# First QKV products among the normalised tiles, and shared expert weights loaded during the last attention stage

**Profiler page.** One profiled execution on the slowest core, in us unless ns is written; L12 is line 12 of the kernel. 1 busy time (PEld: TensorE's weight loads), 2 busy tenths in 40 slices (PEclk: granted clock), 3 DMA queues, 4 the chain that ended last, 5 costly groups with the idle time before them and its releaser, 6 DMA issues.

```text
span 2872.0 us, 32933 instructions; the slowest of 8 cores (2802.7 to 2872.0 us)
## 1 busy us (share of the span) xinstructions
PE 2166.8 (75%) x10882; PEld 1014.3 (35%) x10882; DVE 899.0 (31%) x1469; ACT 727.6 (25%) x1004; POOL 815.1 (28%) x865
## 2 busy tenths in 40 slices
PE   1335979699796432999999397787787887879887
PEld 1222434244342010444444143343343433434333
DVE  3555026456367730000001021111111111115667
ACT  3442126356364620110111011111111110122332
POOL 0000145153343620000011265454554544520000
PEclk9999989699797555999999699899998999989998
DMA  9976967476571029411027779999999999988997
GB/s 245 293 247 166 147 126 130 104 128 107 127 127 49 3 50 200 90 73 65 39 85 149 182 147 189 202 187 195 193 190 197 188 190 193 190 173 289 330 335 300
DMA packets 140498, 475.43 MB, mean 166 GB/s; under 512 B 58544, under 2 KB 67504, under 8 KB 100784
## 3 DMA queue, kind: packets, MB, share of 16 engines
q0 software_dynamic: 92176, 278.42, 53.0%
q1 hardware_dynamic: 48160, 194.90, 20.2%
HBM read 1144.69 MB, written 118.10 MB: 440 GB/s over the span
## 4 chain that ended last, share of the span: by engine, by line
PE 41%; DMA 33%; DVE 8%; another core or an unknown queue 7%; issue 6%; ACT 3%; DVEq 1%; POOL 1%; SPq 1%; ACTq 0%; POOLq 0%
DMA y_scr<-y_b,pair_i 17%; PE pb L625 14%; PE pb L736 8%; PE pb L755 8%; DMA ys_b<-ysh_scr 5%; PE pb L804 5%; DMA x_tm<-xs 3%; DMA slot<-wex,widx_i 2%; DMA x_tm<-x 2%; DMA xn_st<-xT_scr 2%; PE pb L777 2%; PE pb L690 2%; DVE st_bn L1015 1%; DVE kr_b L1169 1%
## 5 line engine op out<-in xcount | busy, mean ns | idle before, releaser
L525 POOL DMA_INDIRECT slot<-wex,widx_i x384 | 382.9, 997 | 589.5 <-PE pb L804 349.5
L625 PE MATMUL pb<-xn_st,wbuf 128*128 128x512 bf16 x2048 | 469.8, 385 | 46.6 <-DMA xn_st<-xT_scr 43.8
L804 PE MATMUL pb<-slot,hT 128*128 128x512 bf16 x1536 | 377.6, 404 | 166.3 <-DVE y_b L1229 161.3
L777 PE MATMUL pb<-slot,xgT 128*128 128x512 bf16 x1536 | 353.5, 383 | 65.9 <-DMA slot<-wex,widx_i 57.9
L625 PEld LDWEIGHTS pb<-xn_st,wbuf 128*128 128x128 bf16 x2048 | 201.4, 99 | 300.3 <-issue 70.1
L804 PEld LDWEIGHTS pb<-slot,hT 128*128 128x128 bf16 x1536 | 153.0, 103 | 370.1 <-issue 227.3
L736 PE MATMUL pb<-xT_sh,slot 128*128 128x512 bf16 x1024 | 224.5, 382 | 78.3 <-DMA xT_sh<-xT_scr 78.3
L836 PE MATMUL pb<-slot,at_c 128*128 128x512 bf16 x1024 | 235.5, 393 | 33.7 <-ACT at_c L968 29.5
L777 PEld LDWEIGHTS pb<-slot,xgT 128*128 128x128 bf16 x1536 | 148.7, 99 | 241.6 <-issue 76.5
L755 PE MATMUL pb<-slot,hT_sh 128*128 128x512 bf16 x1024 | 221.8, 379 | 3.0 <-ACT hT_sh L952 3.0
L602 PE MATMUL pb<-id_sb,xn_tm 128*128 128x128 bf16 x512 | 59.7, 309 | 174.7 <-ACT xn_tm L865 174.7
(11 more groups left out here) (138 smaller groups left out, 2339.1 us busy)
## 6 DMA issues: line engine op xcount, KB each, us to landing
wbuf<-wq POOLq DMA_DIRECT2D x64, 512.0 KB, 6.0
y_b<-y_scr SPq DMA_DIRECT2D x32, 1024.0 KB, 29.3
x_tm<-xs SPq DMA_DIRECT2D x16, 1024.0 KB, 9.9
xT_scr<-xT_st SPq DMA_DIRECT2D x32, 512.0 KB, 4.8
x_tm<-x SPq DMA_DIRECT2D x16, 1024.0 KB, 7.9
wbuf<-wk POOLq DMA_DIRECT2D x32, 512.0 KB, 6.1
wbuf<-wv POOLq DMA_DIRECT2D x32, 512.0 KB, 5.8
slot<-wex POOLq DMA_DIRECT2D x16, 1024.0 KB
```

The lines of the kernel that those rows point to most:

```text
L525: g.indirect_dma_start(out=slot[e][:, c * 4096:(c + 1) * 4096], out_offset=None, in_=wex_d, element_offset=c * 128 * 4096, in_offset=bass. ...
L625: mm = t.matmul(pb[j % 2][:, 0:ST], wbuf[j % 3][:, kc * 128:(kc + 1) * 128], bass.AP(xn_st, kc * 128, [[KCN * ST, 128], [HID, 4], [1, 128] ...
L777: mm = t.matmul(pb[2 + b % 2 * 4 + hf][:, 0:512], xgT[b % 2][:, kc * 128:(kc + 1) * 128], slot[e][:, o:o + 512], start=(kc == 0), stop=(kc ...
L804: mm = t.matmul(pb[4 + n % 2][:, 0:512], hT[b % 2][:, dc * 128:(dc + 1) * 128], slot[e][:, w:w + 512], start=(dc == 0), stop=(dc == DCN - 1))
```

**Timings so far.**

| what | value |
|---|---|
| time, median of 3 | 2885.39 us (2878.49 to 2965.82) |
| profiled execution, its own time | 2873.07 us |
| profiled span of the slowest core | 2872.0 us (cores: 2802.7 to 2872.0) |
| busy share of the span | PE 75%, PEld 35%, DVE 31%, ACT 25%, POOL 28% |
| chain that ended last, by engine | PE 41%, DMA 33%, DVE 8%, another core or an unknown queue 7%, issue 6%, ACT 3% |
| DMA | 475.43 MB, mean 166 GB/s |

**Reference program.**

```python
x = hidden                                   # (2, 8192, 2048), f32
xn = layernorm(x)
q, k, v = xn @ Wq.T + bq, xn @ Wk.T + bk, xn @ Wv.T + bv   # 16, 8, 8 heads of 128
q, k = rope(q), rope(k)
def feat(u):                                 # per token and head
    p = (u / max(norm(u), 1e-6)) @ R.T       # 128 -> 64
    return concat(sin(p), cos(p)) / sqrt(128)
kv  = einsum('bhsf,bhsd->bsfd', feat(k), v)  # sum over the heads of one token
s   = einsum('bhsf,bsfd->bhsd', feat(q), kv).reshape(b, s, 2048) @ Wo.T + bo
probs = softmax(xn @ W_router)               # 16 routed experts, top 2
shared = sum of 2 experts: gelu(xn @ up) @ down       # 2048 -> 1024 -> 2048
routed = sum of the top 2: p_e * (gelu(xn @ up_e) @ down_e)
out = x + s * silu(shared + routed)
```

**Modification.**

- Normalisation takes the 16 tiles of `x` first and those of `xs` second; the token-major store `xtm` and the logits go with the second half.
- From the seventh tile on (`LEAD = 6`), each tile is followed on PE by one QKV product of stage 0 and on ScalarE by the eviction of the product before; `xn_st` for stage 0 is loaded when the first four tiles are stored. 26 of the 32 products lie there, 6 behind it. The rank matmuls come behind those six on PE. The QKV buffers get addresses of their own beside the normalisation's.
- The buffers of the attention stages are laid out anew. GpSimd issues 7 chunks of the first shared expert in the last rotation, 7 more chunks at its end, and the last 2 (chunks 2 and 3 of the second expert) when the last transpose of the core is done.
- The 32 slot scatters stand in the second rotation, two per step; the loads of `xT_sh` stand ahead of the last attention store.

```diff
@@ -45,6 +45,7 @@
     STG = ST // 16
     SGC = ST // 16
     NOC = H + HKV + HKV
+    LEAD = 6
 
     nc = bass.Bass("TRN2", target_bir_lowering=False)
 
@@ -115,30 +116,34 @@
     pair_f = sbuf("pair_f", [128, NBLK], F32)
     half_f = sbuf("half_f", [128, NBLK], F32)
 
+    c2 = ExitStack()
+    xn_st = sbuf("xn_st", [128, KCN * ST], BF16, c2)
+    wbuf = [sbuf(f"wbuf{i}", [128, 2048], BF16, c2) for i in range(3)]
+    q_f = [sbuf("q_f0", [128, H * ST], BF16, c2)]
+    k_f = [sbuf("k_f0", [128, HKV * ST], BF16, c2)]
+    v_gf = [sbuf("v_gf0", [128, HKV * ST], BF16, c2)]
+
     c1 = ExitStack()
     x_tm = [sbuf(f"x_tm{i}", [128, HID], F32, c1) for i in range(3)]
     xn_tm = [sbuf(f"xn_tm{i}", [128, HID], BF16, c1) for i in range(2)]
     xT_st = [sbuf(f"xT_st{i}", [128, HID], BF16, c1) for i in range(2)]
     c1.close()
 
-    c2 = ExitStack()
+    q_f.append(sbuf("q_f1", [128, H * ST], BF16, c2))
+    k_f.append(sbuf("k_f1", [128, HKV * ST], BF16, c2))
+    v_gf.append(sbuf("v_gf1", [128, HKV * ST], BF16, c2))
+    rn_b = [sbuf(f"rn_b{i}", [128, ST], F32, c2) for i in range(4)]
+    kr_b = [sbuf(f"kr_b{i}", [128, ST], F32, c2) for i in range(2)]
+    rrA = [sbuf(f"rrA{i}", [128, ST], F32, c2) for i in range(8)]
+    qr_b = [sbuf(f"qr_b{i}", [128, ST], BF16, c2) for i in range(8)]
+    sq_b = [sbuf(f"sq_b{i}", [128, ST], BF16, c2) for i in range(8)]
+    cos_sb = sbuf("cos_sb", [128, TC], BF16, c2)
+    sin_sb = sbuf("sin_sb", [128, TC], BF16, c2)
     fq = sbuf("fq", [128, STG * 256], BF16, c2)
     fk = sbuf("fk", [128, STG * 128], BF16, c2)
     attn_st = sbuf("attn_st", [128, H * ST], BF16, c2)
...
     v16_b = [sbuf(f"v16_b{i}", [128, 128], BF16, c2) for i in range(2)]
     am_b = [sbuf(f"am_b{i}", [128, 256], BF16, c2) for i in range(2)]
...
     st_bn = [sbuf(f"st_bn{i}", [128, 24], F32, c2) for i in range(2)]
     st_mv = [sbuf(f"st_mv{i}", [128, 2], F32, c2) for i in range(2)]
     st_sd = [sbuf(f"st_sd{i}", [128, 1], F32, c2) for i in range(2)]
@@ -295,16 +300,21 @@
             y.dma_start(out=dst[:], in_=src).then_inc(d_const_sp, 16)
 
         def ln_store(G):
-            if G < NG:
+            if G >= NG:
                 y.wait_ge(a_nrm, G + 1)
-                y.dma_start(out=xtm_dram[G * 128:(G + 1) * 128, :],
+                y.dma_start(out=xtm_dram[(G - NG) * 128:(G - NG + 1) * 128, :],
                             in_=xn_tm[G % 2][:]).then_inc(d_tm[G % 2], 16)
             y.wait_ge(v_ev, G + 1)
             y.wait_ge(a_ev, G + 1)
-            y.dma_start(out=xT_dram[G], in_=xT_st[G % 2][:]).then_inc(d_xT[G % 2], 16)
+            y.dma_start(out=xT_dram[(G + NG) % NT], in_=xT_st[G % 2][:]).then_inc(d_xT[G % 2], 16)
+
+        def xn_load(st):
+            ap = bass.AP(xT_dram.tensor, (NG + st * 4) * 128 * HID,
+                         [[HID, 128], [128 * HID, 4], [1, HID]])
+            y.dma_start(out=xn_st[:], in_=ap).then_inc(d_xn_in, 16)
 
         for G in range(NT):
-            src = xs_d if G < NG else x_d
+            src = x_d if G < NG else xs_d
             g = G % NG
             if G >= 3:
                 y.wait_ge(a_nrm, G - 2)
@@ -313,6 +323,10 @@
                         in_=src[g * 128:(g + 1) * 128, :]).then_inc(d_x[G % 3], 16)
             if G >= 2:
                 ln_store(G - 2)
+            if G == LEAD:
+                y.wait_ge(d_xT[0], 16 * 2)
+                y.wait_ge(d_xT[1], 16 * 2)
+                xn_load(0)
         ln_store(NT - 2)
         ln_store(NT - 1)
 
@@ -328,24 +342,10 @@
 
         y.wait_ge(d_xT[0], 16 * NG)
         y.wait_ge(d_xT[1], 16 * NG)
-        for st in range(NST):
-            if st >= 1:
-                y.wait_ge(p_qkv, st * NOC)
-            ap = bass.AP(xT_dram.tensor, (NG + st * 4) * 128 * HID,
-                         [[HID, 128], [128 * HID, 4], [1, HID]])
-            y.dma_start(out=xn_st[:], in_=ap).then_inc(d_xn_in, 16)
-            if st >= 1:
-                att_store(st - 1)
-        att_store(NST - 1)
-
-        y.wait_ge(d_slot, 16 * 32)
-        y.dma_start(out=pair_i[:], in_=bass.AP(slot_dram.tensor, 0,
-                                              [[16, 128], [128 * 16, NBLK], [1, 1]]),
-                    allow_slow_non_contiguous=True).then_inc(d_tokix, 16)
-
-        y.wait_ge(d_att, 16 * NST)
-        y.wait_ge(p_av, NST * STG)
-
+        for st in range(1, NST):
+            y.wait_ge(p_qkv, st * NOC)
+            xn_load(st)
+            att_store(st - 1)
         def xsh_load(st):
             if st >= 2:
                 y.wait_ge(p_shu, (st - 1) * 16)
@@ -353,8 +353,19 @@
                          [[HID, 128], [128 * HID, 4], [1, HID]])
             y.dma_start(out=xT_sh[st % 2][:], in_=ap).then_inc(d_xsh[st % 2], 16)
 
+        y.wait_ge(p_phi, NST * NHEADS)
+        y.wait_ge(p_nsq, NST * NHEADS)
+        y.wait_ge(g_cos, NST * NHEADS)
+        y.wait_ge(v_rsin, NST * NHEADS)
         xsh_load(0)
+        y.wait_ge(p_sc, NST * STG)
         xsh_load(1)
+        att_store(NST - 1)
+        y.wait_ge(d_slot, 16 * 32)
+        y.dma_start(out=pair_i[:], in_=bass.AP(slot_dram.tensor, 0,
+                                               [[16, 128], [128 * 16, NBLK], [1, 1]]),
+                    allow_slow_non_contiguous=True).then_inc(d_tokix, 16)
+
         for T in range(NG):
             if T % 4 == 0 and 2 <= T // 4 + 1 < NST:
                 xsh_load(T // 4 + 1)
@@ -450,6 +461,23 @@
             g.tensor_mul(qr_b[k % 8][:], src,
                          cos_sb[:, st * ST:(st + 1) * ST]).then_inc(g_cos, 1)
 
+        def slot_scatter(q):
+            if q == 0:
+                g.wait_ge(v_idx, 3)
+                g.wait_ge(d_zero, 16)
+                g.wait_ge(d_const_sp, 16 * 11)
+            for k, pos in ((0, pos1_i), (1, pos2_i)):
+                g.indirect_dma_start(
+                    out=slot_dram, in_=tok_sb[:, k * 256 + q * 16:k * 256 + (q + 1) * 16],
+                    in_offset=None,
+                    out_offset=bass.IndirectOffsetOnAxis(ap=pos[:, q:q + 1], axis=0)
+                ).then_inc(d_slot, 16)
+
+        def sh_load(e, c):
+            r = (e * 8 + c) * 128
+            g.dma_start(out=slot[e][:, c * 4096:(c + 1) * 4096],
+                        in_=wex_d[r:r + 128, :]).then_inc(d_ex[e][c], 16)
+
         for j in range(NOC):
             w_load(0, j)
         for st in range(NST):
@@ -468,27 +496,30 @@
                         for j in qkv_of(gi, i):
                             if j + 3 < NOC:
                                 w_load(st + 1, j + 3)
-
-        g.wait_ge(v_idx, 3)
-        g.wait_ge(d_zero, 16)
-        g.wait_ge(d_const_sp, 16 * 11)
-        for q in range(NG):
-            for k, pos in ((0, pos1_i), (1, pos2_i)):
-                g.indirect_dma_start(
-                    out=slot_dram, in_=tok_sb[:, k * 256 + q * 16:k * 256 + (q + 1) * 16],
-                    in_offset=None,
-                    out_offset=bass.IndirectOffsetOnAxis(ap=pos[:, q:q + 1], axis=0)
-                ).then_inc(d_slot, 16)
-        g.wait_ge(d_slot, 16 * 32)
-
-        g.wait_ge(d_att, 16 * NST)
-        g.wait_ge(p_av, NST * STG)
-        g.wait_ge(a_av, NST * STG)
-        for c in range(8):
-            for e in range(2):
-                r = (e * 8 + c) * 128
-                g.dma_start(out=slot[e][:, c * 4096:(c + 1) * 4096],
-                            in_=wex_d[r:r + 128, :]).then_inc(d_ex[e][c], 16)
+                    if st == 1 and 1 <= gi <= 4:
+                        slot_scatter((gi - 1) * GH + i)
+                    if st == NST - 1 and 1 <= gi <= 2 and k - GH < 7:
+                        if k == GH:
+                            g.wait_ge(p_qkv, NST * NOC)
+                            g.wait_ge(p_pq, st * NHEADS)
+                            g.wait_ge(g_cos, st * NHEADS)
+                            g.wait_ge(p_vt, st * STG)
+                        sh_load(0, k - GH)
+
+        g.wait_ge(g_cos, NST * NHEADS)
+        g.wait_ge(p_pq, NST * NHEADS)
+        g.wait_ge(p_nsq, NST * NHEADS)
+        sh_load(1, 0)
+        sh_load(1, 1)
+        sh_load(0, 7)
+        g.wait_ge(p_phi, NST * NHEADS)
+        g.wait_ge(v_arg, NST * NHEADS)
+        g.wait_ge(a_sin, NST * NHEADS)
+        for c in range(4, 8):
+            sh_load(1, c)
+        g.wait_ge(p_vt, NST * STG)
+        sh_load(1, 2)
+        sh_load(1, 3)
 
         def gather(b):
             if b >= 3:
@@ -580,38 +611,18 @@
         t.wait_ge(d_const_sp, 16 * 11)
 
         def logits(G):
+            g = G - NG
             t.wait_ge(v_ev, G + 1)
             t.wait_ge(a_ev, G + 1)
-            if G == 0:
+            if g == 0:
                 t.wait_ge(d_const_pool, 80)
-            if G >= 2:
-                t.wait_ge(v_lg, G - 1)
+            if g >= 2:
+                t.wait_ge(v_lg, g - 1)
             for kc in range(KCN):
-                mm = t.matmul(pb[4 + G % 2][:, 0:16], xT_st[G % 2][:, kc * 128:(kc + 1) * 128],
 ```

(78 more changed lines are left out.)

**Predicted.** The prediction took the shared weight load to be all on the path before the shared experts, and normalisation to become DMA-bound. From 2885 us it took 75 for the gap and 35 for the front: 2775 us, range 2740 to 2825.

**Effect.** New time over old: 0.9711, so faster.

| what | before | changed |
|---|---|---|
| median of the undisturbed executions | about 2885 us | about 2802 us |
| ratio of fast executions | 1 | 0.9711, 95% interval 0.9659 to 0.9764 |
| profiled execution, span of the slowest core | 2873.07, 2872.0 us | 2801.17, 2800.1 us |
| spans of the cores | 2802.7 to 2872.0 | 2753.4 to 2800.1 |

The kernel became 2.9% faster, 83 us (2887 us, the median of all executions of before, x 0.0289; by the interval 68 to 98 us). Between the two profiled executions it is 72 us. Some executions of both kernels run with a lowered clock on one die (up to 2966 and 2977 us); the ratio leaves them out.

A forecast was written before the change was run, and what follows sets the result against it.

The forecast's parts named there:

- the gap ahead of the shared experts: Between last attention core and first shared matmul: load of 16 shared weight chunks is all on the path; 75 us gained.
- the front: Normalisation and first QKV stage: 26 of 32 products move forward, normalisation becomes DMA-bound, rotation starts near 350 us; 35 us gained.
- nearly all the gap goes: Before the shared experts: 14 chunks issued early, some 100 us of room for 80 us of transfers; 75 us gained.
- the bare routing chain: After normalisation: six products (about 23 us), rank matmuls and rest of routing, formerly hidden, precede first rotation; about 50 us.
- nothing, or a few us: Second rotation: the 32 slot scatters move there, where GpSimd is busy 69 of 180 us; hardly any effect on time.
- The routed blocks, forecast unchanged: After the shared experts: they keep their instructions and should keep their time.
- The risk that was named: Normalisation slowed beyond the moved products' worth, routing chain bare, early loads delaying last rotation: about 2900 us; over 2% slower 0.02.

**Why the prediction was right, and where its sum was off.**

The prediction was 2775 us (2740 to 2825) as 75 us from the gap ahead of the shared experts and 35 us from the front. It came out at about 2802 us: 83 us gained instead of 110. Direction and both mechanisms hold, and the gap is the larger part, as forecast. Stretch by stretch, each taken at its latest core, the two traces differ by 72 us in all: front 32, gap 51, last attention stage 17, and against them second stage 8, routed blocks 16 and last part 5. The last four had no term of their own; that they cancel down to 12 us is luck and not reckoning.

**Main cause of the gain: the shared weights are there when attention ends.** Before, PE stood 78 us on the slowest core for transfers issued only after the last attention core. With weights, x tiles and the store put back behind attention in the old order, the time from the core to the first down product grew from 84 to 133 us in the mean of the cores, and the kernel had a ratio to before of 0.984 instead of 0.971. With the weights alone put back, behind the store, it was 125 us. So 41 of the 49 us are the weights, and 8 the x tiles. The wait that the trace of before names, for the x tiles (78.3 us on that core), was the last to end, not the cause: with the x tiles loaded ahead PE still waited 54 us and more for the first four chunks.

**The step that was mis-sized: "nearly all the gap goes", 75 us.** On the slowest cores PE's 78.3 us of waiting became 4.6 us and then 22.2 us more, so 52 us were gained. The forecast counted the chunks and the free transfer time (80 us of work, 100 us of room) and took no account of what else must cross the same transfer engines just then. The last attention store, 8 us when alone, took 40 us among the early chunks and the second load of x tiles, and ScalarE had to wait for it since its output lies over the store's source. The chunks are what slows it: with the x tile load alone beside it, it took 12 to 15 us. Nor was the room used up, since the DMA engines of the slowest core stood nearly still for 25 us (share 0.04) between the seventh chunk and the eighth.

With the first eight activations freed of that wait, the time from the core to the first down product fell from 85 to 62 us and PE's 22 us wait was gone: this one term is 22 of the 23 us missing at that place. With all 16 chunks issued right behind the last core, together with the store, the same cost shows at full size: the store took 116 us and the gain of the whole change was nearly gone (ratio 0.996).

The Trainium skill, page "DMA: Bandwidth & Descriptors", section "Queues, rings and completion order", says that a DMA engine takes turns, packet by packet, between the queues that have work for it, so a transfer in a second queue is not behind the first but shares with it. The trace agrees as far as it goes: the store landed in 116 us while 16 chunks of 1 MB were under way, in 40 where only the later of the early chunks were, in 8 alone. That it is turn-taking between the queues, and not the memory behind them, was not tried by itself.

**The front: 35 us forecast, 27 measured.** Normalisation was forecast to end near 300 us and did so at 294 (median), since the added weight transfers fill the DMA engines (0.98). The rotation was to start near 350. PE's first matmul of it came at 344, but VectorE, whose routing chain stands before its part of the rotation, started at 360 in the median of the cores, 23 us earlier than before.

Off was the bare routing chain: it was put at 50 us behind the last tile and took 65 on the slowest core (294 to 359 us). The 23 us counted for six products and the 25 us that the chain behind the rank matmuls took before make 48. Measured are 28 us up to the rank matmuls, since the six products wait for weights, and 37 behind them: the same VectorE operations take 36.5 us instead of 24.6, because GpSimd now does its first rotation operations beside them and four small ones last until GpSimd is done (5.8 us for one that took 0.2). With the products put back behind normalisation this part took 24.7 us again on every core. The forecast took the chain's hidden time for its bare time and put nothing for GpSimd's work beside it.

With all products put back behind the normalisation the first stage ended 28 to 31 us later than with the changed front on the same chip, and the kernel's ratio to before was 0.980 instead of 0.971, with intervals that overlap.

**The scatters: "nothing, or a few us" had two sides.** The second stage became 9 us longer (178 to 187), and with the scatters taken out of it, it took 181: 6 or 7 of the 9 us are theirs. In the last rotation, which they left, something was gained that was not forecast: before, the last stage took 132 to 142 us on the four cores of die 0 (cores 0 to 3, the slowest core among them), and 115 us on die 1 (cores 4 to 7); changed, it takes 117 us on all, with the early chunk issues in it. So up to 25 us were gained there on single cores, 17 on the slowest, against 9 in the median. The trace of before shows VectorE standing there for nothing that the profile names, beside back-to-back scatters (core 1):

```profile
1004.02 0.69 DVE L1163 SCALAR_TENSOR_TENSOR rrA<-pb,rn_b 128x512 f32<-128x512 f32 x1 [3.55 <-issue]
1006.97 0.49 DVE L1169 TENSOR_SCALAR kr_b<-rrA,offr_sb 128x512 f32<-128x512 f32 x1 [2.25 <-issue]
1008.64 0.69 DVE L1172 SCALAR_TENSOR_TENSOR rrA<-kr_b,rrA 128x512 f32<-128x512 f32 x1 [1.19 <-issue]
```

That the scatters are what holds it up was not tried by itself; every kernel here without them in that place has a last stage of 114 to 117 us in the median.

**What was given back.** The routed blocks, forecast unchanged, took 7 us more in the median of the cores (16 at the latest cores), and the last part 4 us more. Before, the cores ended the shared experts 53 us apart (1530 to 1583), now 22 us (1469 to 1491), so their transfers meet more. The altered kernels show the same order on each of their two chips (on one, 24 or 25 us apart with 1022 to 1027 us and 40 apart with 1017; on the other, 16 apart with 1012 and 63 apart with 1008), but no run changes this alone. In sum the slowest core gained 92 us up to the end of the shared experts and 72 us at its end.

The risk that was named, weights and x tiles making normalisation slower than the moved products are worth, was real in size (64 us longer) but smaller than the 104 us of products moved into it.

**What to carry to other kernels.**

When bulk loads are moved ahead into a quiet stretch, list every small transfer that has a waiter in the same stretch, and look up whose buffer it holds: its time is no longer the one it had alone. Here an 8 us store became 40 us, and a wait placed one buffer later, with no less synchronisation, took 22 us of standing away. A wait that ends last in the profile names the transfer that was served last, not the one that made the queue long; put one back alone before believing it. And a chain that was hidden and is laid bare must be priced beside its new neighbours: here 25 us of small VectorE operations became 37 beside GpSimd.

**What the hardware showed that was not expected.**

- One store of 2 MB took 8 us alone, 12 to 15 us beside a load of 2 MB, 35 to 40 us beside that and part of the weights, and 106 to 116 us beside 16 chunks of 1 MB (f32 read, bf16 written), though it was issued on another engine's queue.
- Equal cores with equal programs were served unequally. With the weights issued only after the store, PE's wait for its first chunk was 23 to 24 us on four cores and 40 to 48 us on the other four, one of each in every pair of neighbouring cores, and the short wait fell to the one whose attention ended first. The kernel before has the same order in all four pairs (39 to 42 us against 77 to 102). With weights and store issued at once the order is there too, but the waits differ little (12 to 15 us against 15 to 18). No run isolates the cause.
- TensorE's granted clock was 1.00 in normalisation before, with PE busy a quarter of the time, and 0.84 with QKV products among the tiles (PE busy 149 of 222 us), a mix of 2.4 and 1.2 GHz. It cost nothing that shows, as that stretch is bound by transfers.
- A VectorE operation of 0.17 us (`TENSOR_SCALAR`, SBUF to SBUF) lasted 5.8 us on all eight cores of both dies when GpSimd did elementwise work beside it, and ended with it; the 16 additions just before it, which read PSUM, took 4.30 us with and without GpSimd's work.
- VectorE stood up to 3.6 us at a time beside back-to-back scatters of GpSimd on one die and not on the other. The Trainium skill, page "SBUF — State Buffer", section "SBUF: two separate sides", describes a port pair that the two engines share as an exclusive lock. It names as contenders VectorE operations in a two-port mode or with two inputs in SBUF; the longest stand shown above (3.55 us) came before one that reads one input from PSUM (`rrA<-pb,rn_b`). So the trace fits that only in part, the difference between the dies does not follow from it, and no run here isolates it.
